# Twelve mask additions take later places on GpSimd's queue in a conditioned attention kernel

### What is the reference?

```python
scores = jnp.einsum('bhqd,bhkd->bhqk', q / math.sqrt(HEAD_DIM), k)
scores = scores + attention_bias                     # (16, 16, 256, 256)
scores = jnp.where(src_mask, -jnp.inf, scores.astype(jnp.float32))
probs = jax.nn.softmax(scores, axis=-1).astype(v.dtype)
ctx = jnp.einsum('bhqk,bhkd->bhqd', probs, v)
```

### Which lines change?

The twelve ticks of `EARLY_MASK_AT` are replaced. In absolute ticks the pieces stood at 714 to 1250, and stand at 1321 to 1486 after it. The pieces, their size and their number are the same, and their order among themselves too. After it, the sequence on GpSimd's queue is: `x` of lane 0 in the last turn (tick 1316), two pieces, the row addition of lane 3 (1337), one piece, the first root of lane 1 (1358), two pieces, the second root and `x` of lane 1 (1386, 1393) with a piece behind each other to the third of the next burst (1394, 1408, 1422), the first root of lane 2 (1426), the keys of the first sequence (1427), two pieces, the second root of lane 2 (1463), one piece, `x` of lane 2 (1470), one piece, then lane 3's first root (1512) and the mask of the fourth burst (1547).

```diff
@@ -41,7 +41,7 @@
 TURN_SLOTS = 44
 SLOT_TICKS = 7
 ATTENTION_AT = 1526
-EARLY_MASK_AT = (-812, -770, -690, -622, -544, -502, -436, -396, -356, -316, -302, -276)
+EARLY_MASK_AT = (-205, -190, -175, -160, -146, -132, -118, -104, -88, -72, -56, -40)
 MOVED = {
```

### What does the profiler show before the change?

One profiled execution on the slowest core, in us unless ns is written; L12 is line 12 of the kernel. 1 busy time (PEld: TensorE's weight loads), 2 busy tenths in 40 slices (PEclk: granted clock), 3 DMA queues, 4 the chain that ended last, 5 costly groups with the idle time before them and its releaser, 6 DMA issues. The chain is left out here.

```text
span 878.7 us, 21523 instructions
## 1 busy us (share of the span) xinstructions
PE 781.7 (89%) x7349; PEld 675.4 (77%) x7349; DVE 669.7 (76%) x2216; ACT 582.0 (66%) x1249; POOL 634.1 (72%) x532
## 2 busy tenths in 40 slices
PE   3669779877996999999999999999994999999996
PEld 1557668656775788878888787878773999999996
DVE  4366998999879999979999898989884455555541
ACT  2036565555545888879888798888882676766661
POOL 1033666777857999999999999999961355566563
PEclk9579999898997999999999999999996999999999
DMA  7840111110012656555565565655500000000000
GB/s 274 258 136 24 38 39 47 46 30 25 13 61 83 186 184 208 181 174 163 180 207 170 186 194 163 197 162 194 190 17 1 1 24 24 24 24 24 24 25 25
DMA packets 90009, 92.85 MB, mean 106 GB/s; under 512 B 7532, under 2 KB 85268, under 8 KB 89780
## 3 DMA queue, kind: packets, MB, share of 16 engines
q1 hardware_dynamic: 87860, 87.36, 31.3%
q10 hardware_dynamic: 1728, 3.15, 1.2%
q0 software_dynamic: 320, 1.05, 0.4%
HBM read 87.32 MB, written 4.23 MB: 104 GB/s over the span
## 5 line engine op out<-in xcount | busy, mean ns | idle before, releaser
L1401 POOL TENSOR_TENSOR b_bias<-b_bias,b_mask_sum 128x1024 f32<-128x1024 f32 (+1 forms) x134 | 304.7, 2313 | 1.3
L1202 ACT ACTIVATE b_prob<-b_prob,b_lowest 128x256 f32<-128x256 f32 x512 | 227.6, 503 | 19.9 <-DVE b_lowest L1299 18.8
L1299 DVE CUSTOM_DVE_ANT_0 b_prob<-ps,b_bias 128x256 f32<-128x256 f32 x512 | 193.4, 419 | 23.5 <-PE ps L1096 16.1
L1111 PE MATMUL ps<-ident,b_prob 128*128 128x128 f32 x1024 | 141.6, 279 | 7.6 <-ACT b_prob L1202 4.4
L1111 PEld LDWEIGHTS ps<-ident,b_prob 128*128 128x128 f32 x1024 | 114.3, 143 | 22.8 <-issue 11.7
L1309 DVE COPY b_pT<-ps 128x512 f32<-128x512 f32 x128 | 87.4, 683 | 1.2 <-PE ps L1111 0.9
L1211 ACT ACTIVATE b_pT<-ps 128x512 f32<-128x512 f32 x128 | 75.6, 590 | 16.3 <-PE ps L1111 16.2
L822 POOL TENSOR_TENSOR a_st<-a_st,halves 128x1 f32<-128x1 f32 x32 | 24.5, 766 | 72.6 <-DVE a_st L765 72.6
L418 PE MATMUL ps<-c_h_part,w_ff 128*128 128x256 f32 x256 | 74.2, 290 | 0.8 <-DVE c_h_part L1585 0.8
L420 PE MATMUL ps<-c_h_part,w_ff 128*128 128x256 f32 x256 | 73.4, 287 | 0.0
L419 PE MATMUL ps<-c_h_part,w_ff 128*128 128x256 f32 x256 | 73.2, 286 | 0.0
(11 more groups left out here) (197 smaller groups left out, 2122.1 us busy)
## 6 DMA issues: line engine op xcount, KB each, us to landing
b_bias<-in_fside_Bx16xSxS SPq DMA_DIRECT2D x64, 1024.0 KB, 5.3
x_lane<-in_x SPq DMA_DIRECT2D x16, 256.0 KB, 2.8
out<-c_rot SPq DMA_DIRECT2D x16, 256.0 KB, 2.1
a_ada<-ada_scratch ACTq DMA_DIRECT2D x12, 256.0 KB, 3.2
b_ff_raw<-in_ff SPq DMA_DIRECT2D x8, 256.0 KB, 5.2
rows<-in_rows SPq DMA_DIRECT2D x1, 1152.0 KB, 12.2
p_w<-in_L_cond_W SPq DMA_DIRECT2D x1, 1024.0 KB, 9.7
w_sr_w<-in_sr_w SPq DMA_DIRECT2D x2, 512.0 KB, 7.8
```

Of the source, the lines that this page charges most:

```text
L1111: last = pe.transpose(ps[:, T_BANK + x % 2, j * P:(j + 1) * P], prob[:, x % NP_, j * P:(j + 1) * P], t["ident"][:, :])
L1202: act.activation(prob[:, r, j * S:(j + 1) * S], prob[:, r, j * S:(j + 1) * S], ACT.Exp, bias=lowest[:, r, j:j + 1], scale=-1.0).then_inc(e ...
L1299: dve.tensor_tensor_reduce(prob[:, r, j * S:(j + 1) * S], ps[:, S_BANK + e, j * S:(j + 1) * S], bias[y % BURSTS][:, 2 * e + j, :], -1.0, 3 ...
L1401: done = pool.tensor_tensor(part, part, mask_sum[b % LANES][:, c:c + 1, :].to_broadcast([P, n, S]), ALU.add)
```

### How long did it take before?

| | before |
|---|---|
| time, median of 3 | 879.37 us |
| profiled execution: its own time / its span | 880.48 us / 878.7 us |
| mean granted TensorE clock | 0.95 |
| TensorE busy | 781.7 us (89%) |
| VectorE busy | 669.7 us (76%) |
| ScalarE busy | 582.0 us (66%) |
| GpSimd busy | 634.1 us (72%) |
| line 1401 on GpSimd (134 additions) | 304.7 us |
| first and last start of the early pieces | 141.76 and 235.36 us |

### What was expected?

It took VectorE as the limit in the first layers' last turns and GpSimd's queue in the seam. Losses of 5 to 9 us less 4 us gave 1 to 5 us, taken as 3.6: 883.0 us, range 877.5 to 888.5 us.

### Faster or slower?

New time over old: 1.0072, so slower.

After the change the kernel takes 886.52 us (median of six runs, 884.81 to 889.01), beside 879.8 us for the kernel before (median of six, 878.38 to 883.90). The ratio is 1.0072 with a 95% interval of 1.0046 to 1.0097, so the change costs 6.7 us by the medians and 4.0 to 8.5 us by the interval.

What follows compares the result with a forecast made beforehand.

Steps and rivals of the forecast that it cites:

- What the old places cost: Last turns of the first layers: about half of twelve pieces stretch VectorE by 0.86 us; moving them gives back some 4 us.
- What the seam can absorb: GpSimd's queue in the seam: of 15.1 us of pieces, some 6 us fit idle time and 9 us do not.
- Keys or whole queue: Seam's net delay: 1 us if only the keys count, 5 us if GpSimd's whole queue counts; 3.6 us taken.
- Does the delay pass to the end?: Attention behind the seam: GpSimd has no gap, so delay reaches the end unless TensorE or VectorE sets the pace.
- The rival: First layers' freed VectorE time worth 10 us, attention hides all but the keys' 5 us: 874 us; faster, chance 0.22.

Runs made afterwards that it cites:

- the last kernel: The kernel before, twelve pieces in their old places, each addition replaced by two power instructions on two columns; 875.19 us, ratio 0.9949.

### Why the prediction had the direction and not the size

The main cause of the outcome: in the seam GpSimd's queue has nearly no room, so the twelve additions (15.1 us) push its later work back by 10.7 us; they had cost 5.2 us in the first layers; and attention, whose pace GpSimd sets, carries the difference of 5.45 us to its end. With the twelve additions left out the kernel took 876.2 us, 10.3 us less than with them in the new places and 4.8 us less than with them in the old ones. With each replaced, in the new places, by two power instructions that take as long on GpSimd and no longer hold VectorE, it took 887.0 us, so it is their place in the queue that costs. The prediction said 883.0 us, 3.6 us slower than before; measured were 886.52 us, 6.7 us above the median of the kernel before run beside it.

- **What the old places cost.** The prediction gave back 4 us, as about half of the pieces stretch a VectorE instruction by 0.86 us. The trace gave back 5.2 us up to the last turn's first `x`. The hold was real: with the pieces in the old places but replaced by power instructions that hardly touch memory, no instruction of line 774 took more than 0.75 us (1.62 before) and the kernel took 875.2 us instead of 881.0. It wasn't the whole: the prediction took it that no other GpSimd work slides, and here it does. A piece ahead of a lane's own addition of 128x512 pushed it onto a VectorE instruction of one column (line 749), which took 1.29 us in the kernel before and 0.21 us in the one after. With the power instructions this stayed (1.30 us). In the one profiled execution of that kernel half of the stretch's 5.2 us came back; of the other 2.8 us, 1.1 us are this meeting and 1.35 us multiplications at a lower granted clock. The Trainium skill says of this in "SBUF — State Buffer", section "Who interferes with whom": "A DVE instruction with two SBUF inputs contends with a GpSimd instruction that reads SBUF". The additions agree: line 710, with two inputs of full width in SBUF, took 2.97 us for two beside them, and line 1265, whose first input is in PSUM, 0.86. The power instructions also read SBUF, two columns, and line 710 kept its 0.88 us beside them; there the measurement decides.
- **What the seam can absorb.** The prediction counted 6 us of idle GpSimd time as room. 4.4 us were absorbed (15.1 - 10.7). One idle stretch of 1.77 us stayed empty ahead of lane 1's second root, because VectorE, which feeds that root, was itself held by the pieces; with replacements that don't hold VectorE it was gone. In the profiled execution of before, 1.7 us of the idle time were due to a granted clock of 0.83 from 250 to 260 us, which made 16 multiplications take 5.41 us instead of 3.72. Beside the seam of the kernel without the pieces, which had the full clock there, the new one is 12.4 us longer, so only 2.7 us were absorbed. An idle time read from one execution is no fixed room.
- **Keys or whole queue.** The prediction set bounds of 1 us (only the keys count) and 5 us (the whole queue counts) and took 3.6. This is the step that failed: there was no reason to go between them, as the whole queue counts. In the profiles the keys of the first sequence came 1.5 us later (262.25 against 260.79 us), close to the 1 us forecast, and didn't set the end. The fourth burst's mask came 5.45 us later, and every keys step of attention as well, to the last (638.94 against 633.48 us). That the upper bound of 5 us lies so near 5.45 is in part luck: both of its terms were too small, 4 us given back where it was 5.2 and 9 us not absorbed where it was 10.7.
- **Does the delay pass to the end?** The prediction made it depend on whether TensorE or VectorE sets attention's pace. Neither does, though no engine's waits between 300 and 640 us name GpSimd. With 7.0 us of additions taken from two bursts far behind the seam, the changed kernel took 879.5 us instead of 886.5. The prediction also said that GpSimd runs without a gap behind the seam. One gap of 4.61 us stands there, behind the fourth burst's mask, in both kernels; it didn't take up the delay, as it waits for lane 3, whose first root stands at the end of the full queue and was itself 5.5 us late (275.12 against 269.59 us).
- **The rival.** Faster, 874 us, because VectorE's freed time is worth 10 us: the freed time was worth 5, and the seam cost twice that.
- **The order within the seam.** Three additions put behind a root that had waited 3.6 us for them gave 885.7 us, no gain beyond the noise. GpSimd had no idle time from there to lane 3's first root and the fourth burst's mask, so the sum of its work set when these start.

The profiled executions differ by 4.3 us in span and the medians by 6.7 us. Of the 5.45 us, 1.2 us are given back behind attention in the profile. The profiled execution before lay 0.7 us above the median of its six and the one after 1.7 us below, which makes up the difference; what moves single executions isn't shown. The two changed kernels with the same queue lie in the same place: the one with power instructions in the new places 6.0 us above before, and the one with the other order 4.7 us.

### What carries over to other kernels?

An engine that is busy in every slice of a stretch and never waited for by name can still set its pace: look at whether its steps keep their distance when something ahead of them moves, and then count every microsecond put on its queue since its last idle time as lost. Work moved out of a stretch where it holds VectorE is only a gain if its new place has real idle time on its own engine; sum up that engine's queue first, and treat the waits and the order inside a full queue as secondary. Replacing an instruction with one as long that moves nearly no data separates what an instruction costs as a place in the queue from what it costs its neighbours, as long as one looks at what its place pushes onto whom.

### What did the runs show of the hardware?

- A power instruction on 128x2 values took GpSimd 0.69 us behind another instruction, more than half of the 1.26 us of an addition on 128x512, yet it didn't hold VectorE: two instructions of line 710 took 0.88 us beside such ones and 2.97 us beside the additions, and VectorE was 36.01 us busy from 240 to 290 us beside 44.82 us with the additions.
- The hold doesn't need a wide VectorE instruction: one of 128x1 with both inputs in SBUF took 1.29 to 1.30 us beside a GpSimd addition of 128x512, and 0.21 us without one.
- The granted clock in the same stretch of the program differed between executions: 0.83 and 1.00 from 250 to 260 us, at nearly the same work, worth 1.7 us. Earlier, from 30 to 60 us, it was 0.62 in the profiled executions of before and after and 1.00 in that without additions, which reached the second turn's first `x` at 142.3 us instead of 139.7. The higher clock isn't what made it later: the first root of that execution started at 42.1 us where those of before and after started at 39.0 and 39.1, and why isn't shown.
- The ten times of the last kernel lie in two groups, 874.1 to 875.3 and 878.0 to 880.5 us, so they spread over 6.4 us, where the medians compared lie 5.8 us apart. The 17 times of the kernel before spread over 5.8 us too (878.24 to 884.04). What parts them isn't shown.
